# Ten heads of Q in the first stage instead of five, and eleven attention steps for each later head instead of nine

## What was changed

Ten heads of Q, not five, are made in the first stage: behind tiles 4 and 5 one half each (heads 0 and 1), none behind tiles 6 and 7, two behind tile 8 (the second halves of heads 0 and 1), and the two halves of one head behind each of the tiles 9 to 16 (16 is the turn after the last tile). Before, tiles 4, 6, 8 to 13, 15 and 16 had one half each, and tiles 5, 7 and 14 none. The other 22 heads are made in the attention over 11 steps each (242 in all) and no longer 27 heads over 9 steps each (243 in all): 6.4 Q matmuls a step in the first five of the 11, 5.3 in the other six. The transpose of K for a tile now waits until the one before it has been evicted, not the one before that. The last K transpose is issued in the middle of the first of the two last halves.

```diff
--- before.py
+++ after.py
@@ -84,16 +84,17 @@
 NCH, NGR = CH0[NI], GR0[NI]
 
 
-Q_FILL = {4: [(0, 0)], 6: [(1, 0)], 8: [(0, 1)], 9: [(1, 1)], 10: [(2, 0)], 11: [(2, 1)],
-          12: [(3, 0)], 13: [(3, 1)], 15: [(4, 0)], 16: [(4, 1)]}
-NH1 = 5
+Q_FILL = {4: [(0, 0)], 5: [(1, 0)], 8: [(0, 1), (1, 1)]}
+for _h in range(2, 10):
+    Q_FILL[_h + 7] = [(_h, 0), (_h, 1)]
+NH1 = 10
 QG = []
 for _t in range(NT + 1):
     QG += Q_FILL.get(_t, [])
 NQ1 = len(QG)
 QG += [(h, qc) for h in range(NH1, NH) for qc in range(2)]
 QIDX = {g: i for i, g in enumerate(QG)}
-PAIR = 9
+PAIR = 11
 QSTEPS = (len(QG) - NQ1) // 2 * PAIR
 
 
@@ -107,7 +108,7 @@
     if g < 0:
         return 0
     p, r = g // PAIR, g % PAIR + 1
-    return min((len(QG) - NQ1) * 32, 64 * p + (r * 8 if r <= 4 else 32 + (r - 4) * 32 // 5))
+    return min((len(QG) - NQ1) * 32, 64 * p + (r * 32 // 5 if r <= 5 else 32 + (r - 5) * 32 // 6))
 
 
 FF0 = QSTEPS + 4
@@ -576,8 +577,8 @@
 
             def k_transpose(t):
                 e.wait_ge(ke_ok, t + 1)
-                if t >= 2:
-                    e.wait_ge(kte_ok, t - 1)
+                if t >= 1:
+                    e.wait_ge(kte_ok, t)
                 e.transpose(psKT[:, t % 2 * 128:(t % 2 + 1) * 128], knat[:, t % 2 * 128:(t % 2 + 1) * 128],
                             ident[:]).then_inc(kt_ok, 1)
 
@@ -616,7 +617,7 @@
                     kv_product(t - 1, 20, 32)
                 for h, qc in Q_FILL.get(t, []):
                     for dt in range(32):
-                        if t == NT and dt == 20:
+                        if t == NT and qc == 0 and dt == 20:
                             k_transpose(NT - 1)
                         q_matmul(QIDX[(h, qc)], dt)
```

## What the kernel has to compute

```python
xn = _layernorm(x, axis=-1)
x = x + _L0_attn_ref(xn, Wq, Wkv, Wo) + _L0_ffn_ref(xn, w_q, scales)

# attention: 32 query heads of 128, one shared K and V head
q = (xn @ Wq).reshape(B, S, 32, 128)
k, v = split(xn @ Wkv)
scores = einsum('bqhd,bkd->bhqk', q, k) * scale + slopes * rel   # causal
probs = softmax(scores)
out = einsum('bhqk,bkd->bqhd', probs, v).reshape(B, S, 4096) @ Wo

# ffn: one product with a dequantised weight
W = (w_q - 128) * scales           # blocks of 32 columns
einsum('bsi,oi->bso', xn, W)
```

## Baseline

| what | before |
|---|---|
| median of 3 runs | 1915.44 us |
| the profiled execution, time and span | 1915.61 us, 1914.1 us |
| TensorE matmul busy | 1812.6 us (95%) |
| VectorE busy | 871.5 us (46%) |
| ScalarE busy | 741.3 us (39%) |
| Q matmuls (L557) | 431.0 us busy, 18.2 us idle before them |
| largest wait of TensorE: for the pass `xn_tm` | 52.4 us, 8 times, the longest 23.9 |

### Profiler output for the unedited kernel

How to read it: one execution, slowest core, us unless ns; L and a number is a source line. 1 busy time by engine, 2 the same in 40 slices (tenths; PEclk the granted TensorE clock), 3 DMA queues, 4 the chain that set the end, 5 groups by cost and what they waited for, 6 DMA issues and landing times.

```text
span 1914.1 us, 29225 instructions; the slowest of 8 cores (1908.9 to 1914.1 us)
## 1 busy us (share of the span) xinstructions
PE 1812.6 (95%) x10709; PEld 956.1 (50%) x10896; DVE 871.5 (46%) x1737; ACT 741.3 (39%) x1004; POOL 52.0 (3%) x102
## 2 busy tenths in 40 slices
PE   2799899999999999999989999999999999999999
PEld 2566555555555555555544444444444444444444
DVE  4554277777777777777774312221222122122210
ACT  4666387777777777777774000000000000000000
POOL 0000000000000000000000000000000000000000
PEclk9889999999999999999999999999999999999999
DMA  9857321221221222122125854564465456545620
GB/s 246 238 190 189 66 36 33 45 39 30 45 45 23 45 45 34 34 45 44 25 45 95 176 106 105 127 134 97 108 134 122 101 115 135 113 101 124 134 66 22
DMA packets 30522, 174.94 MB, mean 91 GB/s; under 512 B 3504, under 2 KB 7600, under 8 KB 15792
## 3 DMA queue, kind: packets, MB, share of 16 engines
q0 software_dynamic: 14112, 102.80, 31.1%
q1 hardware_dynamic: 16272, 70.26, 10.5%
HBM read 259.06 MB, written 16.78 MB: 144 GB/s over the span
## 4 chain that ended last, share of the span: by engine, by line
PE 89%; issue 4%; ACT 2%; DVE 2%; DMA 2%; DVEq 0%; ACTq 0%; SPq 0%
PE psE L709 23%; PE psE L675 23%; PE psQ L557 19%; PE psV L670 6%; PE psT L652 6%; PE psS L638 5%; PE psKV L596 3%; DMA xblk<-x 2%; PE psV L557 2%; PE psT L573 2%; ACT xn_tm L484 1%; DVE qat L385 1%; DVE sb L402 1%; ACT pt L533 1%; ACT pb L522 0%
## 5 line engine op out<-in xcount | busy, mean ns | idle before, releaser
L675 PE MATMUL psE<-xnt,wit 128*128 128x512 bf16 x2005 | 447.3, 379 | 3.2 <-DVE wit L428 1.0
L557 PE MATMUL psQ<-xnt,wqs 128*128 128x512 bf16 x1794 | 431.0, 379 | 18.2 <-DVE qat L385 12.8
L709 PE MATMUL psE<-qat,wot 128*128 128x512 bf16 x2007 | 444.6, 379 | 2.2
L533 ACT COPY pt<-psT 128x1024 bf16<-128x1024 bf16 (+5 forms) x384 | 292.5, 796 | 142.0 <-PE psT L652 142.0
L522 ACT ACTIVATE pb<-sb,mx 128x2048 bf16<-128x2048 f32 (+7 forms) x256 | 322.1, 1258 | 49.3 <-DVE mx L402 47.9
L709 PEld LDWEIGHTS psE<-qat,wot 128*128 128x128 bf16 x2048 | 200.5, 98 | 241.5
L402 DVE CUSTOM_DVE_ANT_0 sb<-psS,rel_s 128x1024 f32<-128x1024 f32 (+3 forms) x256 | 261.4, 1021 | 130.1 <-PE psS L638 112.3
L675 PEld LDWEIGHTS psE<-xnt,wit 128*128 128x128 bf16 x2048 | 199.8, 98 | 240.0 <-issue 1.8
L455 DVE SCALAR_TENSOR_TENSOR wit<-wit,sct 128x4096 bf16<-128x4096 bf16 x31 | 137.2, 4425 | 318.8 <-DMA wit<-wqi 318.8
L557 PEld LDWEIGHTS psQ<-xnt,wqs 128*128 128x128 bf16 x1888 | 173.8, 98 | 180.8 <-issue 15.4
L464 DVE TENSOR_TENSOR xo<-psE,xo 128x512 f32<-128x512 f32 x64 | 41.2, 686 | 375.4 <-PE psE L675 375.4
(11 more groups left out here) (44 smaller groups left out, 604.1 us busy)
## 6 DMA issues: line engine op xcount, KB each, us to landing
xblk<-x SPq DMA_DIRECT2D x16, 2048.0 KB, 11.9
wqs<-wq POOLq DMA_DIRECT2D x32, 1024.0 KB, 8.5
wit<-wqi POOLq DMA_DIRECT2D x32, 1024.0 KB, 11.0
wot<-wo POOLq DMA_DIRECT2D x32, 1024.0 KB, 17.5
xo<-xT SPq DMA_DIRECT2D x32, 512.0 KB, 17.3
out<-xo SPq DMA_DIRECT2D x32, 512.0 KB, 13.4
wkvb<-wkv POOLq DMA_DIRECT2D x1, 2048.0 KB, 25.4
sct<-scales SPq DMA_DIRECT2D x32, 64.0 KB, 16.2
```

The costliest lines, as they stand in the source:

```text
L533: e.copy(bass.AP(pt, c0, [[18 * 512, 128], [512, b - a], [1, 128]]), psT[:, i % 2 * 1024:i % 2 * 1024 + (b - a) * 128].rearrange("p (i c) ...
L557: ins = e.matmul(q_bank(i)[:], wqs[:, w0:w0 + 128], xnt[:, dt * 1024 + qc * 512:dt * 1024 + (qc + 1) * 512], start=(dt == 0), stop=(dt == 31))
L675: return e.matmul(e_bank(ob, half), wit[ob % 3][:, dt * 128:(dt + 1) * 128], xnt[:, dt * 1024 + half * 512:dt * 1024 + (half + 1) * 512], ...
L709: ins = e.matmul(e_bank(ob, half), wot[ob % 4][:, h * 128:(h + 1) * 128], qat[:, h * 1024 + half * 512:h * 1024 + (half + 1) * 512], start ...
```

## Expected

The prediction took TensorE to bound the kernel where the change acts. The moved halves' plus and minus 71 us cancel, and 1915.4 - 6.7 - 1 - 2.4 + 5 = 1910.3 us, with a range of 1900 to 1922 us.

## On the chip

Change in run time: +0.78%.

| what | before | after |
|---|---|---|
| median | 1915.4 us | 1930.4 us |
| ratio, with its 95% interval | | 1.0078 [1.006, 1.0096] |
| span of the profiled execution | 1914.1 us | 1929.0 us |
| first scores (the first stage ends) | 230.6 us | 293.3 us |
| from there to the first matmul of the output product (the attention) | 808.5 us | 760.8 us |

Some executions, with one die at a lower granted clock, were longer; the ratios here and the times of the experiments leave them out. The last three rows add up to the span. The first stage became 62.7 us longer, the attention 47.7 us shorter, and the output stage stayed. 62.7 - 47.7 = 15.0 us is the whole loss (spans: 14.9). Ten halves are 320 matmuls; the chain of waits of the kernel after shows 32 of them in 6.91 us, 0.216 us each, 69.1 us in all.

The account below looks back on a forecast made before the run.

Parts of the forecast that it names:

- Within 2%: Whole kernel: the measured time would lie within 2% of the time before the change; chance 0.96.
- The first stage: First stage: ten halves of Q, 320 matmuls, add about 71 us, less 6.7 us at tile 14 and at most 1 us.
- the tile that had none: First stage, tile 14: TensorE waited there for the layer norm's ScalarE pass, so a half is nearly free; about 6.7 us gained.
- the swap of tiles 5 and 6: First stage: filling tile 5 with a half and emptying tile 6 gains at most 1 us.
- The price of a matmul: Both stages: 32 Q matmuls, one half, take about 7.1 us on TensorE, from 31 in 6.85 us.
- The waits for the eviction of the Q bank: Attention: 12.8 us of waits over 54 halves; the ten moved halves take theirs along, 2.4 us gained.
- The K transpose: First stage: its stricter wait costs nothing, as that eviction precedes on VectorE one that TensorE awaits anyway.
- the waits for its copies: Attention: with 5.8 Q matmuls a step instead of 7.1, TensorE's waits for ScalarE's copies, 11.3 us, grow by 5 us.
- The way to end slower that was named: Attention, long score rows: ScalarE sets the pace once Q is thinner, some 0.6 us for each of 30 heads, 18 us.

## Review

### Why the prediction was wrong

The forecast was 1910 us (1900 to 1922) and the kernel took 1930.4 us, 0.8% more than before and not 0.3% less. "Within 2%" held; direction and range did not. The main cause of the outcome: **with fewer Q matmuls a step, TensorE no longer covers a chain of 6.6 us over VectorE and ScalarE that each head has once, and its waits for ScalarE's copies of the transposed probabilities rose from 11.3 to 26.3 us.** With the same Q matmuls merely shifted into the first two of each head's eight steps those waits fell to 14.0 us and the time to 1921.2 us; shifted out of them, 34.0 us and 1941.0 us. With 320 matmuls put back into the attention they fell to 12.4 us, and the 320 cost 43.8 us in place of 69.1.

- **The first stage: right, the sum in part by luck.** The prediction added 71 us for ten halves and took off 6.7 for the tile that had none and 1 for the swap of tiles 5 and 6, 63.3 us together; measured 62.7 us. The parts: 69.1 us of matmuls, less 6.3 over the tiles from 8 on, among which tile 14 was the one without a half, less 1.0 for the swap (half behind tile 5, none behind tile 6), plus a wait of 2.2 us for the weights of head 2 that was not foreseen. The last 1.3 us are luck: so much earlier the first Q half started in the execution after (78.6 us and 80.0), and the cores of one execution of the kernel before differ as much in that (78.4 to 80.0). One half moved from tile 15 to tile 14 in the kernel before, with nothing else changed, brought 5.3 us at that place, and the medians moved by 5.2 us.
- **The price of a matmul: a little high.** The prediction took 7.1 us for 32, from a row with 31 of them in 6.85 us; 32 took 6.91 us, 0.216 us each. The error of 2 us cancels between the two stages. The Trainium skill, page "TensorE: Matmul & The Clock Gate", section "Back-to-back issue gap", has two figures for 512 columns, about 131 ns sustained in a real kernel and about 216 ns from its formula for the single gap. This case's trace agrees with the second, in streams of 32 with their weight loads.
- **The waits for the eviction of the Q bank: wrong by a little.** They were to fall by 2.4 us with the ten halves and fell by 0.9: fewer waits (16 and not 20), but up to 1.4 us long and not 1.0.
- **The K transpose: right.** Its stricter wait shows nowhere among the waits of TensorE.
- **The step that failed: "the waits for its copies, 11.3 us, should grow by about half, 5 us".** They grew by 15.0 us. The step scaled a wait with ScalarE's busy share, from 76% to 83% (it became 80%). But the wait was no matter of shares. It sat at one place in a head's eight steps. The first step makes the scores of the widest row block (2,048 columns); behind them come a row minimum on VectorE, a 2.0 us exp and a 0.8 us copy on ScalarE, and only then may TensorE write the second five of the ten transposes that it has in the third step. That takes 6.6 us, in some heads up to 6.9. The trace of before already had this wait in 14 heads, 0.57 or 0.85 us, and just in those with 12 or 13 Q matmuls in the first two steps; heads with 14 to 16 had none. The change took the mean from 14.2 to 11.6, so most heads now wait, and in the kernel after each matmul fewer ahead of that place, from 13 down to 10, made the wait longer by about its own 0.216 us.
- **The way to end slower that was named** (in the steps with long score rows ScalarE sets the pace, 18 us, 1923 us) had the right steps, nearly the right size and, in the exp and the copy, part of the chain. It took ScalarE's pace for the reason; with ScalarE's work unchanged, the time moved by 20 us between the two spreads of the Q matmuls.

The ledger of the attention: 69.1 us of matmuls left it and it became 47.7 us shorter, so 21.4 us were lost. The waits of TensorE that the profile lists there rose from 30.7 to 45.1 us, 14.4 of the 21.4. The other 7.0 us are in no listed wait, and their cause stays open. Part may lie behind the last Q matmul: from there to the output product it is 59.0 us, 53.8 before, with one step more (19, and 18 before). Of these 5.2 us, 1.9 are waits for the copies and so are listed already; what the extra step costs was not tried. That the shift into the first two steps brought back only 11.0 us agrees with such a remainder, and with the second place that it opened: 17 waits, 6.4 us, ahead of a transpose group in the later steps, from which the matmuls were taken.

### What to carry to other kernels

- Filler work that moves out of a loop is worth its own time only where TensorE is the longest chain of every step. List the waits that are there already by their place in the cycle; each one marks a chain that is longer than the work ahead of it, and that place loses first. Here the busy shares of 75 to 80% did not show it.
- Spread the filler by what each step has to cover, not evenly, and look again for the place that opens next. End each accumulation group with a step when its bank is evicted by a program that goes by steps. Cut inside the steps, the same work in nearly the same spread cost 65 to 75 us more here.
- A place where TensorE idles and then runs at the lower clock is nearly free for work: of a half of 6.9 us put there, 5.3 us were gained when it was moved alone, and 6.3 in the kernel with all ten halves.

### What the runs showed that was not expected

- One bank, two programs in lockstep: a group boundary inside a step cost up to 2.6 us each, 72.0 us over 42 waits, where boundaries at the ends of steps cost 11.9 us over 16 in the kernel after. The Trainium skill, page "PSUM — Partial Sum Buffer", section "PSUM bank collisions raise a hardware error", says that the hardware does not hold one engine back while another uses the same bank, so that the program must. This kernel's TensorE does wait, by semaphore, for the whole eviction; no run of this case shows what happens without the wait.
- The granted clock was lower where such waits came often. With more Q in the first steps and halves cut inside steps it was 0.97 from 830 to 930 us, where TensorE was busy 86.75 us of 100; the kernel after had 1.00 and 94.46 us there. One fall: TensorE had stood still for 2.33 us up to 836.20, and from 837 to 839 the granted clock was 0.55, so mostly at the lower level, 1.2 GHz. Over the whole attention it was 0.98, and 1.00 with much the same spread in whole halves. That the gaps are the reason was not tried by itself.
- The empty tile 14 of before cost twice: TensorE stood for 3.75 us until ScalarE's pass `xn_tm` was done, and then ten K and V matmuls took 2.13 us and not 1.09. A half of Q fitted in for little.
